# First feed-forward of a macaron layer: r of six blocks as seven half-size products, keys stored and read back turned

### What is the reference?

```python
def ffn(x, W_r, W_k, W_v, mu_r, mu_k):
    x_prev = concat([zeros, x[:, :-1, :]])               # the row before
    xr = mu_r * x + (1 - mu_r) * x_prev
    xk = mu_k * x + (1 - mu_k) * x_prev
    r = sigmoid(xr @ W_r.T)
    k = square(relu(xk @ W_k.T))
    return r * (k @ W_v.T)

def attention(x):                                        # one head of width 1024, causal
    q, k, v = x @ w_q.T, x @ w_k.T, x @ w_v.T
    return softmax(mask(q @ k.T) / 32) @ v @ w_o.T

x = x + 0.5 * ffn(layernorm(x), ...)                     # [8, 4096, 1024], float32
x = x + attention(layernorm(x))
x = x + 0.5 * ffn(layernorm(x), ...)
```

### What was edited?

Blocks 0 and 1 stay as they are. In blocks 2 to 7 of the first feed-forward r is computed as in the second one: of the 2x2 halves of xr and of the weights, sums and differences are formed by VectorE (`dve_sums2` in each block, `dve_weight_sums1` once), seven products of 8 matmuls take the place of eight, partial results pass through ScalarE copies (`act_open`, `act_part`) and VectorE adds (`dve_combine`), and the sigmoid is applied by halves. xk and xr of the next block are built by scaling on VectorE and ScalarE and adding onto the shifted rows, in place of multiply-adds on VectorE. The turned loads of block n+1's normalised rows are issued within block n (n from 3). The second norm of tiles 8 and up is stored to `S_n2`, and keys of blocks 2 to 7 are read back by one turned load for each block; the loads of ak (and so aq) wait for all of these. The order of instructions of every engine in a block is new. Not shown: new buffers and semaphores, changed counts, and the waits of the values stage on the new loads.

```diff
@@ -115,6 +115,18 @@
 ORDER2 = second_order()
+def first_order(n):
+    return ([("k", n, oc) for oc in range(7)] + [("r", n, 0, 1), ("r", n, 0, 5), ("k", n, 7)]
+            + [("r", n, 0, p) for p in (6, 2, 7)] + [("r", n, 1, 1), ("r", n, 1, 5), ("r", n, 0, 4), ("r", n, 1, 6)]
+            + [("r", n, 0, 3), ("r", n, 1, 2), ("r", n, 1, 7), ("v", n, 0), ("r", n, 1, 4), ("r", n, 1, 3)]
+            + [("v", n, m) for m in (1, 2, 3)])
+HOLD = 2
 BLK = list(range(NB)) + list(range(NB - 1, -1, -1))
@@ -194,8 +206,14 @@
         if n > NB:
             continue
         if 2 <= n < NB:
-            for oc in range(8):
-                put(("k", n, oc), late[oc])
+            for key in first_order(n):
+                if len(key) == 4:
+                    put(("W",) + key, {1: 4, 6: 4, 7: 4, 4: 4, 2: 6, 5: 0, 3: 0}[key[3]] + key[2])
+                elif key[0] == "k":
+                    put(key, late[key[2]])
+                else:
+                    put(key, (2, 6, 4, 0)[key[2]], 2)
+            continue
         if n == 0:
             for what in "rv":
                 for m in range(4):
...
@@ -355,13 +376,28 @@
     def sums_before(what, n=None):
         if n is None:
-            return 8 + 4 * "rvk".index(what)
-        return 56 + 12 * (n - NB - 1) + {"k": -4, "r": 0, "v": 4}[what]
+            return 12 + 4 * "rvk".index(what)
+        if n < NB:
+            return 4 * (n - 2)
+        return 80 + 12 * (n - NB - 1) + {"k": -4, "r": 0, "v": 4}[what]
+    def scaled_before(n):
+        return 8 * (n - 3) if n < NB else 40 + 8 * (n - NB - 2)
+    def sigmoids_before(n):
+        return 4 * (n - 2) if n < NB else 24 + 4 * (n - NB - 1)
     def r_buf(n, m):
         if n >= NB:
             return F2["r"][m]
-        return r_first[m - 2] if n == 0 and m >= 2 else ff(n)["r"][m % 2]
+        if n == 0 or n > 1:
+            return r_first[m - 2] if m >= 2 else F1["r"][m]
+        return F1["r"][m % 2]
+    def sr_tr(what, n):
+        return (F1["sr"], F1["tr"]) if n < NB else (s2[what], t2[what])
     pr = [nc.alloc_psum_tensor(f"ps{k}", [128, 1024], F32) for k in range(4)]
...
@@ -462,23 +500,39 @@
     def sp_keys(e, t):
         e.wait_ge(nrm_done[1], t + 1)
+        if t // 4 >= HOLD:
+            e.dma_start(out=rows(S_n2, t), in_=n2_buf(t)[:]).then_inc(n2_st[t % 2], 16)
+            return
         if t // 4 == 1:
             wait_full(e, ("k", 1, 7))
-        elif t // 4 == 2:
-            wait_full(e, ("v", 0, 3))
-        elif t // 4 in (3, 4):
-            e.wait_ge(edge_done, 2)
-        elif t // 4 == 5:
-            for m in (2, 3):
-                wait_emptied(e, ("v", 0, m))
-            e.wait_ge(add_done, 4)
-        elif t // 4 == 6:
+        e.dma_start_transpose(out=K[:, t // 4, :, 128 * (t % 4):128 * (t % 4) + 128],
+                              in_=n2_buf(t)[:]).then_inc(kT_ld[t % 2], 16)
+    def sp_block(e, b):
+        for k in range(2):
+            e.wait_ge(n2_st[k], 16 * (NT // 2 - 4) if b > 5 else 16 * (2 * b - 2))
+        if b == HOLD:
+            wait_full(e, ("W", "r", NB - 1, 1, 3))
+        elif b == 5:
+            e.wait_ge(add_done, NT)
+        elif b == 6:
             for k in (22, 23):
                 e.wait_ge(x1_st[k % XS], 16 * (k // XS + 1))
-        elif t // 4 == 7:
-            wait_full(e, ("r", 6, 3))
-        e.dma_start_transpose(out=K[:, t // 4, :, 128 * (t % 4):128 * (t % 4) + 128],
-                              in_=n2_buf(t)[:]).then_inc(kT_ld[t % 2], 16)
+        elif b == 7:
+            wait_full(e, ("W", "r", 6, 1, 3))
+        if b >= HOLD + 2:
+            e.wait_ge(K_ld[b % 2], 16 * (b // 2 - 1))
+        e.dma_start_transpose(out=K[:, b, :, :], in_=S_n2[S * b:S * b + S, :]).then_inc(K_ld[b % 2], 16)
+    def wait_keys(e, q):
+        b = q // 2
+        if b >= HOLD:
+            e.wait_ge(K_ld[b % 2], 16 * (b // 2))
+            return
+        for k in range(2):
+            e.wait_ge(kT_ld[k], 16 * (q + 1))
     def sp_ffn1(e):
         for t in range(8):
@@ -486,25 +540,40 @@
         e.wait_ge(wv_ld[0], 96)
         for t in range(8, XS):
             sp_x(e, t)
-        for n in range(1, NB):
-            if n == 1:
-                for t in range(8, 12):
-                    sp_turn(e, t)
-                for t in range(2):
-                    sp_keys(e, t)
-                    sp_x(e, XS + t)
+        for t in range(8, 12):
+            sp_turn(e, t)
+        for t in range(2):
+            sp_keys(e, t)
+            sp_x(e, XS + t)
+        for m in (2, 3):
+            sp_keys(e, m)
+        for m in (2, 3):
+            sp_x(e, 12 + m)
+        sp_turn(e, 12)
+        sp_turn(e, 13)
+        for m in range(2):
+            sp_keys(e, 4 + m)
+            sp_x(e, 16 + m)
+            sp_turn(e, 14 + m)
+        for n in range(2, NB):
+            if n > 2:
+                sp_keys(e, 4 * n - 3)
+                sp_x(e, 4 * n + 9)
+                for m in range(4):
+                    sp_turn(e, 4 * n + 4 + m)
             for m in (2, 3):
                 sp_keys(e, 4 * n - 4 + m)
-            for m in (2, 3):
                 sp_x(e, 4 * n + 8 + m)
-            sp_turn(e, 4 * n + 8)
-            sp_turn(e, 4 * n + 9)
-            for m in range(2):
-                sp_keys(e, 4 * n + m)
-                sp_x(e, 4 * n + 12 + m)
-                sp_turn(e, 4 * n + 10 + m)
-        sp_keys(e, NT - 2)
-        sp_keys(e, NT - 1)
+            if n == NB - 1:
+                sp_block(e, HOLD)
+            sp_keys(e, 4 * n)
+            sp_x(e, 4 * n + 12)
+        sp_block(e, 3)
+        sp_block(e, 4)
+        for t in range(NT - 3, NT):
+            sp_keys(e, t)
+        for b in range(5, NB):
+            sp_block(e, b)
     def sp_probs(e, i):
         wid = chunks(i)
...
@@ -682,22 +754,28 @@
         pool_rstd1(e, 15)
         for n in range(2, NB):
             pool_add(e, n - 1, 3)
+            if n > 2:
+                pool_rstd(e, 1, 4 * n - 3)
             pool_rstd(e, 1, 4 * n - 2)
+            if n == NB - 1:
+                pool_fold_loads(e)
             pool_rstd(e, 1, 4 * n - 1)
             pool_rstd1(e, 4 * n + 8)
             pool_rstd1(e, 4 * n + 9)
             if n == NB - 1:
-                pool_fold_loads(e)
+                pool_fold_loads_o(e)
             pool_add(e, n, 0)
+            pool_rstd1(e, 4 * n + 10)
             pool_add(e, n, 1)
-            for m in range(2):
-                pool_rstd(e, 1, 4 * n + m)
-                pool_rstd1(e, 4 * n + 10 + m)
+            pool_rstd1(e, 4 * n + 11)
+            pool_rstd(e, 1, 4 * n)
             pool_add(e, n, 2)
         pool_add(e, NB - 1, 3)
-        pool_rstd(e, 1, NT - 2)
-        pool_rstd(e, 1, NT - 1)
+        for t in range(NT - 3, NT):
+            pool_rstd(e, 1, t)
         wait_full(e, ("v", NB - 1, 3))
+        for k in range(2):
+            e.wait_ge(K_ld[k], 48)
         pool_fold(e, "ak", gk, g_ld["k"])
         wait_full(e, ("M", 15))
         pool_fold(e, "aq", gq, g_ld["q"])
...
@@ -979,8 +1056,15 @@
         for m in range(4):
             pe_turn(e, m)
         pe_start(e)
-        for n in range(1, NB):
-            pe_ffn(e, n)
+        pe_ffn(e, 1)
+        for n in range(2, NB):
+            for key in first_order(n):
+                if len(key) == 4:
+                    pe_product2(e, *key)
+                elif key[0] == "k":
+                    pe_k(e, n, key[2])
+                else:
+                    pe_v(e, n, key[2])
         pe_fold(e, "M", gv, go, g_ld["v"], g_ld["o"])
         for q, p in VORDER:
             if q == "V":
@@ -1027,10 +1111,13 @@
             e.wait_ge(s_done, sums_before(what, n) + at[p])
         if q == 0 and p == 4:
             e.wait_ge(s_done, sums_before(what, n) + 4)
+        if n == 2 and q == 0 and p in (4, 5, 6, 7):
+            e.wait_ge(t_done, {5: 1, 7: 2, 6: 3, 4: 4}[p])
         if n == (NB + 2 if what == "k" else NB + 1) and q == 0 and p in (3, 4, 5, 6, 7):
             at = {5: 1, 6: 2, 7: 3, 3: 4, 4: 4} if what == "k" else {5: 1, 7: 2, 6: 3, 4: 4, 3: 4}
             e.wait_ge(t_done, sums_before(what) + at[p])
-        w, s, t = c3(F2["w" + what], 1024), s2[what], t2[what]
+        w = c3(ff(n)["w" + what], 1024)
+        s, t = sr_tr(what, n)
         if what == "k":
             x = c3(F2["xk"])
             for a in range(2):
...
@@ -1178,8 +1265,10 @@
             e.wait_ge(xnf_ld, 64 * (n - 1))
         else:
             e.wait_ge(xnf2_ld[n % 2], 16 * ((n - NB) // 2 + 1))
-        if n < NB and n >= 2 or n == NB + 2:
+        if n in (2, 3, NB + 2):
             wait_full(e, ("r", n - 2, 3))
+        elif 4 <= n < NB:
+            wait_full(e, ("W", "r", n - 2, 1, 3))
         elif n > NB + 2:
             wait_full(e, ("W", "r", n - 2, 1, 3))
         if n < NB:
@@ -1197,7 +1286,11 @@
         dve_mix(e, n, "xr", lo, hi)
     def dve_gate(e, n, m):
-        wait_emptied(e, ("r", n, m))
+        if 2 <= n < NB:
```

(174 more changed lines are left out.)

### What did one profiled run look like?

One profiled execution on the slowest core, in us unless ns is written; L12 is line 12 of the kernel. 1 busy time (PEld: TensorE's weight loads), 2 busy tenths in 40 slices (PEclk: granted clock), 3 DMA queues, 4 the chain that ended last, 5 costly groups with the idle time before them and its releaser, 6 DMA issues.

```text
span 1393.7 us, 22224 instructions; the slowest of 8 cores (1390.5 to 1393.7 us)
## 1 busy us (share of the span) xinstructions
PE 1356.3 (97%) x6653; PEld 657.6 (47%) x6784; DVE 809.5 (58%) x1558; ACT 622.4 (45%) x1081; POOL 303.2 (22%) x420
## 2 busy tenths in 40 slices
PE   4999999999999999999999999999999999999998
PEld 2444444444444444444444444444444446655654
DVE  5767888862455314433442525344755887788874
ACT  4636555544233324231332333323333647777774
POOL 5065555444400000000110101111322400000000
PEclk9999999999999999999999999999999999999999
DMA  9876666436760001443443434365667955555633
GB/s 203 163 182 153 165 177 144 143 82 138 162 109 1 1 0 28 96 118 72 120 91 68 121 97 101 92 153 120 172 132 184 215 103 93 84 81 84 115 54 74
DMA packets 201205, 156.51 MB, mean 112 GB/s; under 512 B 169968, under 2 KB 169968, under 8 KB 201088
## 3 DMA queue, kind: packets, MB, share of 16 engines
q1 hardware_dynamic: 175312, 76.31, 26.6%
q0 software_dynamic: 25312, 78.66, 25.2%
q10 hardware_dynamic: 464, 0.11, 0.0%
HBM read 76.65 MB, written 58.75 MB: 97 GB/s over the span
## 4 chain that ended last, share of the span: by engine, by line
PE 89%; DVE 5%; issue 2%; DMA 1%; ACT 1%; POOL 1%; SPq 0%; DVEq 0%; POOLq 0%; ACTq 0%
PE ps L950 16%; PE ps L971 15%; PE ps L1066 11%; PE ps L776 8%; PE ps L938 8%; PE ps L763 8%; PE ps L769 7%; PE ps L926 6%; PE ps L1049 5%; PE ps L884 4%; DMA xs<-x 1%; PE ps L894 1%; DVE xr L1105 1%; DVE bn L1077 1%; DVE xk L1105 1%
## 5 line engine op out<-in xcount | busy, mean ns | idle before, releaser
L950 PE MATMUL ps<-K,Q 128*128 128x512 bf16 (+3 forms) x1133 | 232.1, 361 | 1.0
L971 PE MATMUL ps<-V,pT 128*128 128x512 bf16 x1031 | 231.3, 379 | 1.3
L1781 ACT ACTIVATE pc<-ps,nmax 128x512 bf16<-128x512 f32 (+1 forms) x144 | 93.7, 651 | 272.6 <-DVE nmax L1347 187.1
L950 PEld LDWEIGHTS ps<-K,Q 128*128 128x128 bf16 x1152 | 110.6, 98 | 122.1 <-issue 0.2
L971 PEld LDWEIGHTS ps<-V,pT 128*128 128x128 bf16 x1056 | 102.4, 98 | 120.7
L1373 DVE SCALAR_TENSOR_TENSOR x<-ps,linv,x 128x1024 f32<-128x1024 f32 x32 | 41.0, 1283 | 195.8 <-PE ps L971 195.3
L763 PE MATMUL ps<-xk,wk 128*128 128x512 bf16 x628 | 142.1, 382 | 5.3 <-DVE xk L1105 3.8
L1344 DVE TENSOR_REDUCE cmax<-ps 128x1 f32<-128x512 f32 (+1 forms) x144 | 93.0, 646 | 86.5 <-PE ps L950 78.0
L776 PE MATMUL ps<-wv,relu 128*128 128x512 bf16 x611 | 137.1, 379 | 2.8 <-DVE r L1203 1.6
L769 PE MATMUL ps<-wr,xr 128*128 128x512 bf16 x564 | 126.1, 379 | 0.6
L610 POOL TENSOR_TENSOR rstd<-ve,half 128x1 f32<-128x1 f32 x96 | 69.0, 719 | 239.7 <-DVE ve L1081 238.2
(11 more groups left out here) (159 smaller groups left out, 1868.0 us busy)
## 6 DMA issues: line engine op xcount, KB each, us to landing
xs<-x SPq DMA_DIRECT2D x32, 512.0 KB, 4.9
S_x<-xs POOLq DMA_DIRECT2D x32, 512.0 KB, 3.4
x<-S_x SPq DMA_DIRECT2D x32, 512.0 KB, 4.5
out<-x POOLq DMA_DIRECT2D x32, 512.0 KB, 4.8
out<-r POOLq DMA_DIRECT2D x30, 512.0 KB, 7.6
S_n<-xn POOLq DMA_DIRECT2D x32, 256.0 KB, 6.3
wk<-wk POOLq DMA_DIRECT2D x16, 256.0 KB, 7.8
wr<-wr POOLq DMA_DIRECT2D x16, 256.0 KB, 10.1
```

The costliest lines, as they stand in the source:

```text
L950: t = e.matmul(bank(p)[:, 0:w], q3[:, k, 128 * (i % 4):128 * (i % 4) + 128], K[:, c, k, 0:w], start=(k == 0), stop=(k == 7 and c < len(wid ...
L971: t = e.matmul(bank(p + h), c3(pT[g % RING], 128)[:, j, :], V[:, 4 * c + j, 512 * h:512 * h + 512], start=(a == 0 and j == 0), stop=(a == ...
L1781: e.activation(pc[g % RING][:, 0:w], bank(b)[:, 0:w], AF.Exp, bias=nmax[s][:, c:c + 1], scale=0.03125, accum_out=csum[s][:, c:c + 1]).then ...
```

### How long did it take before?

| what | value |
|---|---|
| time, median of 3 runs (lowest to highest) | 1408.17 us (1395.62 to 1528.39) |
| time of the profiled execution | 1395.25 us |
| span of its slowest core (of 8: 1390.5 to 1393.7) | 1393.7 us |
| busy PE, DVE, ACT, POOL | 97%, 58%, 45%, 22% |
| granted TensorE clock, mean of each core | 0.999 to 1.0 |
| chain that ended last: PE | 89% of the span |
| one turned load's issue on SyncE's queue (keys, at 88.84 us) | 1.24 us |
| first fold begins, second fold begins (chain of waits) | 359, 486 us |

### What did the forecast say?

TensorE was taken to bound the first feed-forward. Blocks 3 to 5 lose 18 us, block 6 1, block 2 2, block 7 gains 1.8: 19 us on 1395 gives 1414 us, range 1392 to 1428.

### What happened to the run time?

Change in run time: +3.6%.

| | before | with the change |
|---|---|---|
| median of 4 runs, us (lowest to highest) | 1404.68 (1395.62 to 1528.39) | 1444.41 (1441.47 to 1458.17) |
| ratio, 95% interval | 1 | 1.0358 [1.0325, 1.0391] |
| spans of the profiled execution, 8 cores | 1390.5 to 1393.7 | 1433.5 to 1456.6 |
| mean granted TensorE clock of a core | 0.999 to 1.0 | 0.982 to 0.988 |
| first fold begins, core 3 | 361.9 | 402.6 |

The change made the kernel 3.6% slower. In some executions, whatever the kernel, the cores of a die take some per cent longer at a lower granted clock; every ratio in this document leaves these out and every median holds them, which is why the ratio is not that of the two medians.

The account below looks back on a forecast made before the run.

Parts of the forecast that it names:

- this chain for blocks 3 to 5: Blocks 3 to 5: late turned loads delay difference, scaling, statistics, norm and copy of product 7; TensorE loses 7 to 8 us.
- second norm before the loads at 9.5 us: Blocks 3 to 6: the four turned loads are issued only after a second norm at about 9.5 us.
- product 4 wanted at 20: Within a block: TensorE is ready to start product 4 of r 20 us into the block.
- copy done near 28: Within a block: ScalarE's copy of product 7, which product 4 needs, ends near 28 us.
- the keys cost nothing on the path: Key reads: three of about 10 us and two weight loads end well before the second fold, over 100 us later.
- Blocks 3 to 5, "7 to 8 us" of lost time each, 6 net: Each of blocks 3 to 5: TensorE loses 7 to 8 us; less 1.8 us saved, 6 us; 18 together.
- 1.24 us each: Blocks 3 to 6: issue time of each of four turned loads; with 4.1 us landing, the difference starts at 18 us.
- Block 2, "about 2": Block 2: loses about 2 us, as its turned loads came early.
- Block 6 "about 1", block 7 a gain of 1.8, nothing at the fold: Block 6, with no such norm left, loses about 1 us; block 7 gains 1.8; no term for the fold.
- The side that the prediction named as the strongest against it: First feed-forward: turned loads or norm come earlier, TensorE never waits, kernel ends 10 us earlier at 1385; no separate chance.
- the 10.6 us of saved matmuls: Blocks 2 to 7: seven products save 8 matmuls, 1.8 us a block, 10.6 us over six blocks.

### Why was the prediction right in direction and wrong in size?

**Main cause.** The loss is waiting of TensorE in blocks 2 to 5 of the first feed-forward, and the larger part of it, in blocks 3 to 5, comes from the order of two queues. Product 4 of r's seven (numbered as in the code) may start only when ScalarE has copied product 7 out of its bank; in ScalarE's queue that copy stood behind a norm, the norm needed statistics that stood in VectorE's queue behind scaling and difference, and the difference waited for four turned loads. With the copies moved ahead of the norm and one add ahead of the scaling, nothing else touched, the kernel took 1417.35 us in place of 1444.41: 27 of the some 49 us by which it stood above 1395.6 us, the lowest time of the kernel before in the same series. On core 3 blocks 3 to 5 fell from 51.2 to 52.4 us each to 43.6 to 43.9. Block 2 has a cause of its own (point 2), which this move left as it was.

The prediction named this chain for blocks 3 to 5, and its times in a block held for the most part: second norm before the loads at 9.5 us (in block 4 it ran from 8.4 to 9.6), product 4 wanted at 20 (22), copy done near 28 (29). It also said that the keys cost nothing on the path; alone, beside eight products, they measured a ratio of 0.9986. And it forecast slower, which was right. But 1414 us with a range to 1428 was well short of 1444. Three terms were too small:

1. *Blocks 3 to 5, "7 to 8 us" of lost time each, 6 net.* They lost 9.8 to 10.9 net on core 3. The wait before product 4 was 7.3 to 9.2 us, near the 7 to 8 expected. Two terms were missing. A smaller wait before product 7, for the copy of product 6, took 1.0 to 1.9 us a block. And the sum had nothing for the clock: in the 4.6 us after the longest wait it was granted at 0.55, so TensorE was busy 41.6 to 42.2 us in a block where it needed 39.9. That is about 2 us a block, and with the 4.4 us by which its busy time was longer in block 2 some 10 of the 41 us. The loads were also later than reckoned at 1.24 us each: the four of block 4 took 7.0 us to issue, and the difference began at 19.8 us, not 18. That product 4 was wanted 2 us later too is why the wait still came out near the forecast: two errors that offset each other.
2. *Block 2, "about 2".* It lost 11.4 us (54.9 against 43.5). The prediction looked at the loads of this block and not at what was new in it: four differences of the weights' halves, 7.0 us of VectorE (the second of them took 3.4 us, the others 1.2) ahead of the sums that product 5 needs, in a block where VectorE is busy 43 us and TensorE needs 39.9. TensorE waited 6.5 us for the sums and then 4.0 us before product 7, whose bank ScalarE frees by copying product 6; that copy came after a second norm which waited for GpSimd. TensorE ran slower after both waits. With the differences left out, on top of the two reordered queues, the waits fell to 3.8 and 1.0 us, block 2 from 54.4 to 47.6 us and the kernel from 1417.35 to 1411.64. It still stood 7.7 us above the 39.9 us of its matmuls, so part of block 2's loss is not explained by them.
3. *Block 6 "about 1", block 7 a gain of 1.8, nothing at the fold.* Near enough on core 3 (0.3 lost, 0.7 gained). But the slowest core counts. On core 5 block 6 lost 4.0 us, 2.6 of them in a wait for a VectorE add, and the first fold waited 3.6 us for the weights ao, whose load may only start after the last product k and landed 21.1 us (median) later; that core is 50.3 us late at the fold, core 3 40.7.

These sum on core 3 as 11.4 + 10.9 + 9.8 + 10.2 + 0.3 - 0.7 = 41.9 us of block time, less 1.2 us by which block 2 began earlier: the 40.7 us seen.

The side that the prediction named as the strongest against it, that TensorE never waits and the kernel ends 10 us earlier, was tested by a kernel with queues reordered, loads a block earlier and weight differences in block 1: it took 1423.46 us, with two waits of 1.7 to 2.7 us for ScalarE's copies in each of blocks 3 to 5. With the loads alone a block earlier the kernel took 1433.14 us: in block 4 they held SyncE's queue for 9.35 us, a store behind them was late, and TensorE waited 4.9 us for another copy. Whether any order brings the 10.6 us of saved matmuls home stays open. What is shown is that none of the five orders measured did, the change's own among them, and that the best of them still had waits of 0.5 to 1.1 us at four places of a block: 43.6 us or more against 41.4 with eight products.

All of this rests on engines that take their instructions in order. In block 4 ScalarE stood idle for 8.38 us before the norm, though the product that the copy behind it takes had been finished for the last 5.4 us of them: the copy did not overtake the norm. The Trainium skill, page "TensorE: Matmul & The Clock Gate", section "Architectural detail: the array is 16× 32×32, not 1× 128×128", says that ScalarE and VectorE keep strict FIFO order; the trace agrees.

### What carries over to other kernels?

When work moves from a full engine to several half-empty ones, don't ask how busy they are; for each copy or add that frees a bank, list what stands ahead of it in its queue and what that waits for, through every queue down to the DMA. Put what frees a bank ahead of work for the next block. A saving of 1.8 us a block needs all such waits of the block together to be under that, and after a wait in which the granted clock falls the matmuls behind it cost more too.

### What did the runs show of the hardware?

- TensorE's granted clock fell with waits that the kernel before did not have (on core 3 none of its waits after 60 us is longer than 0.9 us). Core 3, changed kernel, the wait in block 3 and the 4.6 us behind it:

```profile
185.90:195.30 9.40, 0.18 (x1) 0.03 (x1) 5.91 (x14) 1.96 (x3) 0.81 (x2) 0.68 0.37 133
195.30:199.93 4.63, 4.63 (x13) 1.63 (x14) 1.75 (x2) 2.52 (x5) 0.00 (x0) 0.55 0.00 0
```

  The lower of the two levels is 1.2 GHz, and groups of four matmuls of 512 columns took 1.87 us there against 1.02. The length of one wait does not decide it alone: with ScalarE's queue alone reordered, a wait of 3.2 us was followed by a group at full speed (1.02 us), waits of 5.8, 5.2 and 2.7 us by slow ones (1.86, 1.86, 1.78). The Trainium skill, page "TensorE: Matmul & The Clock Gate", section "What's actually happening", says that the clock is gated by how busy the engine has been lately, with half rate as the idle level; the trace agrees.
- Four turned loads issued back to back took 7.0 to 7.9 us of SyncE's queue in blocks 3 to 5 of the changed kernel and 8.8 to 9.35 when issued a block earlier, but only 5.4 us in some other places (core 3); one alone took 1.22 to 2.83 us. What stood behind them in that queue was issued only after them.
